# A depthwise convolution whose taps are shared out among three engines: three taps on GpSimd, four on VectorE, and three pairs of accumulator banks in turn

## The edit

The accumulators take three pairs of banks in turn (0 to 5), and the centred strip is written back over the accumulator it comes from, so that banks 4 and 5 are no longer a buffer of their own. GpSimd makes taps 4, 5 and 6: three products and two sums, the sum in one of two buffers by turns, one product buffer. Each product has a second operation, the addition of a zero read from a constant. VectorE adds taps 0 to 3. The strip in SBUF between VectorE and TensorE has one buffer in place of two. Normalization, GELU and offsets are placed later in the lists of their engines: the GELU of a strip stands behind the exponential of the next, the offset matmuls behind the averaging of the strip after the next.

```diff
@@ -42,9 +42,10 @@
 PARTS = 3
 WROWS = PARTS * HALF * SG
 SIDE_TAPS = 3
-DW1_VECTOR, DW2_VECTOR = (4, 5), 6
-DW2_SIDE = (5, 6)
+DW1_VECTOR, DW2_VECTOR = (4, 5), 5
+DW2_SIDE = (4, 5, 6)
 DW2_FIRST = DW2_VECTOR - 1 + len(DW2_SIDE)
+SIDE_STEPS = 2 * len(DW2_SIDE) - 1
 PE_TAPS = 4
 
 
@@ -280,8 +281,9 @@
         r = Region()
         OFF = r.take(H, 16)
         l2at = r.at
-        d_xb, d_rs, d_y = (r.take(2, STRIP) for _ in range(3))
-        d_sq, d_side, d_tap = (r.take(STRIP) for _ in range(3))
+        d_rs, d_y = (r.take(2, STRIP) for _ in range(2))
+        d_xb, d_sq, d_tap = (r.take(STRIP) for _ in range(3))
+        d_side = r.take(2, STRIP)
         r.at = l2at
         a_side = r.take(SIDE_TAPS, 2, STRIP)
         r.at = l2at
@@ -452,9 +454,9 @@
 
         def d2_acc(c):
 
-            return banks(2 * (c % 2))
-
-        IN, CEN, VAR = banks(6), banks(4), banks(6)
+            return banks(2 * (c % 3))
+
+        IN, VAR = banks(6), banks(6)
         OFFS = PSUM[:, 6, 0:8 * 16].rearrange("p (r g) -> p r g", r=8)
 
         @block.sync
@@ -1088,11 +1090,11 @@
 
         def d1_part_done(pair, c, j):
 
-            return pair * (NS * 5) + (c * 2 + j + 1)
+            return pair * (NS * (2 + SIDE_STEPS)) + (c * 2 + j + 1)
 
         def d2_side_done(pair, c, j):
 
-            return pair * (NS * 5) + (NS * 2 + c * 3 + j + 1)
+            return pair * (NS * (2 + SIDE_STEPS)) + (NS * 2 + c * SIDE_STEPS + j + 1)
 
 
         @block.vector
@@ -1538,12 +1540,12 @@
                         else:
                             dve.wait_ge(d2_tap, d2_taps_done(pair_d2, c, j - 1))
                         if j == DW2_VECTOR - 2:
-                            dve.wait_ge(d1_part, d2_side_done(pair_d2, c, 2))
-                            dve.tensor_tensor(d2_acc(c), d2_acc(c), d_side, ALU.add).then_inc(d2_tap, 1)
+                            dve.wait_ge(d1_part, d2_side_done(pair_d2, c, SIDE_STEPS - 1))
+                            dve.tensor_tensor(d2_acc(c), d2_acc(c), d_side[:, c % 2, :], ALU.add).then_inc(d2_tap, 1)
                         elif j == DW2_VECTOR - 1:
-                            if c >= 2:
-                                dve.wait_ge(d2_cen, half_done(pair_d2, c - 2, 1))
-                            add_tap(dve, c, j - 1, XBASE, "dw_w", d2_acc(c), d_xb[:, c % 2, :]).then_inc(d2_tap, 1)
+                            if c >= 1:
+                                dve.wait_ge(d2_cen, half_done(pair_d2, c - 1, 1))
+                            add_tap(dve, c, j - 1, XBASE, "dw_w", d2_acc(c), d_xb).then_inc(d2_tap, 1)
                         else:
                             add_tap(dve, c, j, XBASE, "dw_w", d2_acc(c), d2_acc(c)).then_inc(d2_tap, 1)
 
@@ -1551,7 +1553,7 @@
                     dve.wait_ge(d2_rs, strip_done(pair_d2, c))
                     if c >= 2:
                         dve.wait_ge(d2_off, strip_done(pair_d2, c - 2))
-                    dve.scalar_tensor_tensor(out=d_y[:, c % 2, :], in0=CEN, scalar=CENDW, in1=d_rs[:, c % 2, :],
+                    dve.scalar_tensor_tensor(out=d_y[:, c % 2, :], in0=d2_acc(c), scalar=CENDW, in1=d_rs[:, c % 2, :],
                                              op0=ALU.add, op1=ALU.mult).then_inc(d2_y, 1)
 
                 def offsets(c):
@@ -1561,13 +1563,14 @@
                                       ALU.add).then_inc(d2_o, 1)
 
                 for c in range(NS):
-                    taps(c, 0, 4)
+                    taps(c, 0, 3)
+                    if c >= 3:
+                        offsets(c - 3)
+                    taps(c, 3, DW2_VECTOR)
                     if c >= 1:
                         normal(c - 1)
-                    if c >= 2:
-                        offsets(c - 2)
-                    taps(c, 4, DW2_VECTOR)
                 normal(NS - 1)
+                offsets(NS - 3)
                 offsets(NS - 2)
                 offsets(NS - 1)
 
@@ -1708,17 +1711,23 @@
                 settle(pool)
                 pool.memset(PAD[:, XBASE + H:XBASE + H + 1, :], 0.0).then_inc(border, 1)
                 for c in range(NS):
-                    if c >= 1:
-                        pool.wait_ge(d2_tap, d2_taps_done(pair, c - 1, DW2_VECTOR - 2))
+                    if c >= 2:
+                        pool.wait_ge(d2_tap, d2_taps_done(pair, c - 2, DW2_VECTOR - 2))
                     if c == NS - 1:
                         pool.wait_ge(border, pair * 3 + 3)
                     settle(pool)
-                    for to, j in zip((d_side, d_tap), DW2_SIDE):
+                    for n, j in enumerate(DW2_SIDE):
                         dy, dx = TAPS[j]
-                        pool.tensor_scalar(rows8(to), strip(c, XBASE, dy, dx), vc("dw_w", j), None, ALU.mult).then_inc(d1_part, 1)
-                    pool.wait_ge(d1_part, d2_side_done(pair, c, 1))
-                    settle(pool)
-                    pool.tensor_tensor(d_side, d_side, d_tap, ALU.add).then_inc(d1_part, 1)
+                        if n >= 1 and (c >= 1 or n >= 2):
+                            pool.wait_ge(d1_part, d2_side_done(pair, c, 2 * n - 2) if n >= 2 else
+                                         d2_side_done(pair, c - 1, SIDE_STEPS - 1))
+                            settle(pool)
+                        pool.tensor_scalar(rows8(d_tap if n else d_side[:, c % 2, :]), strip(c, XBASE, dy, dx), vc("dw_w", j),
+                                           cs("zero")[:, 0:1], ALU.mult, ALU.add).then_inc(d1_part, 1)
+                        if n >= 1:
+                            pool.wait_ge(d1_part, d2_side_done(pair, c, 2 * n - 1))
+                            settle(pool)
+                            pool.tensor_tensor(d_side[:, c % 2, :], d_side[:, c % 2, :], d_tap, ALU.add).then_inc(d1_part, 1)
                 sample_and_scan_pool(pool, pair)
 
                 pool.wait_ge(sc_x, (pair + 1) * NT + CREDIT)
@@ -1919,6 +1928,11 @@
                     act.wait_ge(d1_tap, d1_taps_done(pair, c, DW1_VECTOR[c % 2] - 1))
                     act.activation(strip(c, XBASE), rows8(d1_acc(c)), ACT.Silu, bias=vc("conv2d_b")).then_inc(d1_act, 1)
 
+                def gelu(c):
+                    act.wait_ge(d2_y, strip_done(pair, c))
+                    act.activation(d_y[:, c % 2, :], d_y[:, c % 2, :], ACT.Gelu, bias=vc("dw_ln_b"),
+                                   scale=vc("dw_ln_g")).then_inc(d2_g, 1)
+
                 for c in range(NS):
                     act.preload_act_table_set("natural_log_exp_and_others")
                     for h in range(2):
@@ -1926,7 +1940,7 @@
                         act.wait_ge(d2_cen, half_done(pair, c, h))
                         if c >= 1:
                             act.wait_ge(d2_var, half_done(pair, c - 1, h))
-                        act.activation(d_sq[:, half], CEN[:, half], ACT.Square, bias=CENDW).then_inc(d2_sq, 1)
+                        act.activation(d_sq[:, half], d2_acc(c)[:, half], ACT.Square, bias=CENDW).then_inc(d2_sq, 1)
                     for h in range(2):
                         half = slice(h * CH, (h + 1) * CH)
                         act.wait_ge(d2_var, half_done(pair, c, h))
@@ -1936,9 +1950,9 @@
                     act.wait_ge(d2_ln, half_done(pair, c, 1))
                     act.activation(d_rs[:, c % 2, :], d_rs[:, c % 2, :], ACT.Exp, scale=-0.5).then_inc(d2_rs, 1)
                     act.preload_act_table_set("gelu_and_others")
-                    act.wait_ge(d2_y, strip_done(pair, c))
-                    act.activation(d_y[:, c % 2, :], d_y[:, c % 2, :], ACT.Gelu, bias=vc("dw_ln_b"),
-                                   scale=vc("dw_ln_g")).then_inc(d2_g, 1)
+                    if c >= 1:
+                        gelu(c - 1)
+                gelu(NS - 1)
                 sample_and_scan_act(act, pair)
 
                 group_norm(pair * 4 + 3)
@@ -2229,7 +2243,7 @@
 
                 def offsets(c):
                     pe.wait_ge(d2_g, strip_done(pair, c))
-                    pe.wait_ge(d2_ln, half_done(pair, min(c + 1, NS - 1), 0))
+                    pe.wait_ge(d2_ln, half_done(pair, min(c + 2, NS - 1), 0))
                     for y in range(8):
                         ins = pe.matmul(OFFS[:, y, :], d_y[:, c % 2, y * W:(y + 1) * W],
                                         WOFF[:, :, :, :].rearrange("p a s g -> p (a s g)"), start=True, stop=True)
@@ -2239,23 +2253,25 @@
                 taps(1)
                 for c in range(NS):
                     pe.wait_ge(d2_tap, d2_taps_done(pair, c, DW2_VECTOR - 1))
-                    if c >= 1:
-                        pe.wait_ge(d2_y, strip_done(pair, c - 1))
                     for h in range(2):
                         half = slice(h * CH, (h + 1) * CH)
-                        pe.matmul(CEN[:, half], cs("center"), d_xb[:, c % 2, half], start=True, stop=True).then_inc(d2_cen, 1)
+                        pe.matmul(d2_acc(c)[:, half], cs("center"), d_xb[:, half], start=True,
+                                  stop=True).then_inc(d2_cen, 1)
```

(15 more changed lines are left out.)

## The program it belongs to

```python
x1 = _dwconv(xc, dw_w, dw_b)                       # second depthwise convolution
x1 = gelu(_layer_norm(transpose(x1, (0, 2, 3, 1)), dw_ln_g, dw_ln_b))   # over the 64 channels
offset = x1 @ off_w.T + off_b

def _layer_norm(x, g, b):
    m = x.mean(-1, keepdims=True)
    v = ((x - m) ** 2).mean(-1, keepdims=True)
    return (x - m) * rsqrt(v + EPS) * g + b
```

## Baseline

| what | value |
|---|---|
| time, median of 3 runs | 2653.6 us (2649.0 to 2656.2) |
| profiled execution, its own time | 2660.74 us |
| its span in the profile | 2658.9 us |
| TensorE matmul (PE) busy | 2269.0 us, 85% |
| VectorE (DVE) busy | 1941.6 us, 73% |
| ScalarE (ACT) busy | 1465.0 us, 55% |
| GpSimd (POOL) busy | 1338.2 us, 50% |
| granted TensorE clock, share of full | 0.934 |

### Its profile

The page is one execution under the profiler, slowest core; times in us unless marked ns, Lnnn a source line. Parts: engine busy times, 40 slices in busy tenths (PEclk is TensorE's granted clock), DMA queues, the critical chain, the costliest instruction groups (busy, mean ns, idle before and its releaser), DMA issues.

```text
span 2658.9 us, 29311 instructions
## 1 busy us (share of the span) xinstructions
PE 2269.0 (85%) x7799; PEld 1160.2 (44%) x7799; DVE 1941.6 (73%) x3324; ACT 1465.0 (55%) x2268; POOL 1338.2 (50%) x1159
## 2 busy tenths in 40 slices
PE   3898869898978999997988977889799699999888
PEld 2397535343433333332336864444344333333333
DVE  5556746698958888885755667567899488888754
ACT  1743523586755666663355346328677366666532
POOL 2231019477847766662322300566788367766432
PEclk9988879899979999998997988899999699999989
DMA  4000453400000010014810009241000000001144
GB/s 173 1 1 0 165 205 98 162 1 0 1 1 1 18 31 16 17 32 124 237 39 1 0 1 325 89 136 80 0 1 1 3 17 16 17 22 27 49 120 119
DMA packets 131749, 155.96 MB, mean 59 GB/s; under 512 B 4951, under 2 KB 107743, under 8 KB 128247
## 3 DMA queue, kind: packets, MB, share of 16 engines
q1 hardware_dynamic: 131575, 154.00, 19.0%
HBM read 81.69 MB, written 72.29 MB: 58 GB/s over the span
## 4 chain that ended last, share of the span: by engine, by line
PE 50%; DVE 24%; issue 11%; ACT 7%; DMA 3%; POOL 2%; SPq 1%; DVEq 1%; ACTq 0%; POOLq 0%
PE PSUM L2190 7%; PE PSUM L701 7%; PE PSUM L2011 4%; DVE BIG L818 3%; DVE BIG L843 3%; PE PSUM L1018 3%; PE PSUM L2246 3%; PE PSUM L1031 3%; PE PSUM L2054 3%; PE PSUM L2252 2%; PE PSUM L2068 2%; PE PSUM L1059 2%; PE PSUM L2210 2%; DVE BIG L850 2%; DVE PSUM L825 2%
## 5 line engine op out<-in xcount | busy, mean ns | idle before, releaser
L818 DVE TENSOR_TENSOR BIG<-PSUM,BIG 128x512 f32<-128x512 f32 x576 | 378.6, 685 | 120.1 <-PE PSUM L1018 75.1
L918 POOL TENSOR_TENSOR BIG<-BIG 128x512 f32<-128x512 f32 x256 | 325.4, 1271 | 189.4 <-DVE BIG L864 169.1
L1082 DVE SCALAR_TENSOR_TENSOR PSUM<-BIG,VECS,PSUM 128x1024 f32<-128x1024 f32 x240 | 309.1, 1288 | 40.0 <-PE PSUM L2011 33.6
L2011 PE MATMUL PSUM<-BIG,WDW 128*128 128x512 f32 x576 | 263.4, 604 | 10.8 <-ACT BIG L1920 10.8
L742 POOL TENSOR_TENSOR BIG<-TOEP,BIG 128x384 f32<-128x384 f32 x84 | 97.2, 1183 | 343.0 <-DVE BIG L1484 343.0
L1018 PE MATMUL PSUM<-BIG,CSTS 128*128 128x512 f32 x512 | 267.6, 604 | 0.0
L1012 PE MATMUL PSUM<-BIG,SELB 120*128 120x512 bf16 x576 | 211.7, 388 | 34.2 <-DVE BIG L818 25.6
L1718 POOL TENSOR_SCALAR BIG<-BIG,VECS 128x1024 f32<-128x1024 f32 x64 | 181.2, 2842 | 51.1 <-DVE PSUM L1542 51.1
L2190 PE MATMUL PSUM<-BIG 128*128 128x381 f32 (+1 forms) x576 | 190.0, 494 | 15.2 <-DVE BIG L749 15.2
L2011 PEld LDWEIGHTS PSUM<-BIG,WDW 128*128 128x128 f32 x576 | 108.0, 192 | 140.4 <-issue 126.3
L1012 PEld LDWEIGHTS PSUM<-BIG,SELB 120*128 120x128 bf16 x576 | 55.7, 97 | 246.1 <-DVE BIG L818 150.0
(11 more groups left out here) (362 smaller groups left out, 5351.3 us busy)
## 6 DMA issues: line engine op xcount, KB each, us to landing
spill<-X SPq DMA_DIRECT2D x18, 1024.0 KB, 6.0
back_spill<-BIG SPq DMA_DIRECT2D x32, 576.0 KB, 3.4
X<-x SPq DMA_DIRECT2D x32, 512.0 KB, 8.1
rows_spill<-X SPq DMA_DIRECT2D x64, 256.0 KB, 3.9
out<-BIG SPq DMA_DIRECT2D x64, 256.0 KB, 3.6
BIG<-rows_spill SPq DMA_DIRECT2D x28, 512.0 KB, 5.1
X<-back_spill SPq DMA_DIRECT2D x14, 896.0 KB, 11.6
BIG<-fc SPq DMA_DIRECT2D x8, 1024.0 KB, 9.6
```

What stands on the lines that cost most here:

```text
L818: dve.tensor_tensor(img(o), img(PSUM[:, (k + q) % 2, :]), pch(c, XBASE, dy, dx), ALU.mult).then_inc(df_p, 1)
L918: pool.tensor_tensor(XS[:, k, :], XS[:, k, :], product_buffer(q), ALU.add).then_inc(df_add, 1)
L1082: return dve.scalar_tensor_tensor(out=rows8(to), in0=strip(c, base, dy, dx), scalar=vc(weights, j), in1=rows8(acc), op0=ALU.mult, op1=ALU.add)
L2011: ins = pe.matmul(img(acc[:, h * CH:(h + 1) * CH]), w[:, j - stored, :], strip(c, base, dy, dx)[:, h * ROWS:(h + 1) * ROWS, :], start=(j = ...
```

## Expected

A ring of waits of 9.81 us a strip bounds the kernel, then TensorE at 9.1 to 9.36. Savings of 19 us less 7 for starts and ends give 12 to 14 off 2653.6: 2641 us, range 2630 to 2652.

## Timing with the edit

New time over old: 0.9954, so close to no change.

The changed kernel takes 2642.5 us (median of 5 runs, 2639.7 to 2646.8) against 2653.6 us: a ratio of 0.9954, 95% interval 0.9936 to 0.9972. Run again beside other kernels it took 2640.1 us against 2659.5, a ratio of 0.9936 (0.9920 to 0.9951). It is faster, by 0.3 to 0.8%.

The account below looks back on a forecast made before the run.

Parts of the forecast that it names:

- ring of waits: Second depthwise stage: waits between engines, not one engine, were said to set the 9.81 us a strip takes.
- TensorE becomes the limit: Strips of the second depthwise stage: after the change TensorE sets the pace, 9.36 us at most, 9.1 by estimate.
- the lighter VectorE and the free banks together: Each strip: VectorE loses a 1.29 us tap, about 8.0 left; the third bank pair takes the scale wait off its path.
- A product with an added zero costs 1.20 us on GpSimd, not 2.84: GpSimd's taps: a product with a second operation costs 1.20 us, as the first stage's scale and shift; 8.9 us a strip.
- The rival: GpSimd's products: the shifted padded-image read costs the 2.84 us; 13.8 us a strip, about 2790 us; chance of slower 0.11.
- The first side sum comes 0.7 us later: Start of the stage: the first side sum from GpSimd is ready after 8.9 us against 8.2.
- The tail with two offset rounds in series costs 3 us: End of the stage: two offset rounds in series replace one 4.78 us wait, about 3 us more at the low clock.
- the saving over the 15 distances of a pair: Between centrings of successive strips: about 0.65 us saved each over 2 x 15 distances, 19 us.
- the sum of 12 to 14 us: Whole kernel: strip saving of 19 us against 7 us for starts and ends, 12 to 14 us off 2653.6.
- lower end of 0.45 us a strip: Strips of the second depthwise stage: the smallest saving in the claimed 0.45 to 0.7 us a strip.

## Looking back

### Why the prediction was right

The forecast was 2641 us, and the changed kernel took 2642.5 against 2653.6. The main cause: before, each strip was tied to the one ahead by a ring of waits of 9.81 us. VectorE had to normalize a strip before it added the side sum and last tap of the next, and the normalization waited 0.61 us for ScalarE's exponential. The third pair of banks lets normalization come after the last tap. That ring no longer sets the pace, TensorE's own 9.09 us a strip become the limit, and with 16 strips in each of two pairs the two stages shrink by 18.7 us. The runs separate it: the banks and the order alone, with all five taps left on VectorE and two plain products on GpSimd, took 2639.1 us against 2658.2 (stages 17.4 us shorter). The tap alone, in the old banks and order, took 2662.4 us against 2658.2, with strips still 9.8 us apart. The third pair of banks and the new order were only run together; that the order needs the banks is read from the program.

Point by point:

- **TensorE becomes the limit, at 9.1 us a strip if the centring matmuls start before the matmuls of the taps are through, at most 9.36 us if they do not.** Right: 9.09 us, and in the steady middle the chain that ended last holds TensorE alone.
- **The forecast gave the lighter VectorE and the free banks together as reasons.** It was right that VectorE's wait for the normalization scale (the exponential) goes away by the banks. What it did not say is that the tap was outside the ring: taken away alone, it turned into a longer wait for the exponential, 1.94 us instead of 0.61. With the banks, leaving the fifth tap on VectorE makes a strip 9.13 us in place of 9.09.
- **A product with an added zero costs 1.20 us on GpSimd, not 2.84.** Right: 1.20 us, read from another stage's multiply-and-add of the same size. The rival was that the shifted read of the padded image costs the 2.84. It is out: the same reads took 1.20 us with the zero and 2.84 without it. Without it the changed kernel took 2793.5 us in one run; the forecast for this case was about 2790. The Trainium skill, "Perfetto Trace Analysis", section "GPSIMD Engine Instruction", holds the span of a GpSimd instruction in a profile to be unreliable and asks for start-to-start spacing or the clock on the wall. By that rule the numbers stand here: two products in a row start 1.18 us apart in the new form and 2.82 in the plain one, and the plain ones set strips 13.76 us apart.
- **The first side sum comes 0.7 us later.** Right: the first centring moved from 11.0 to 11.7 us after the stage opens. With the banks, five taps on VectorE and only two products in the new form it comes at 7.7 us, and that kernel took 2635.3 us against 2658.2.
- **The tail with two offset rounds in series costs 3 us.** Right, a little high: 2.4 us in the first pair, 3.1 in the second (14.6 to 17.7 us from the last centring to the reduction).
- **The term that was mis-sized is the saving over the 15 distances of a pair.** The forecast had 0.65 us each, 19 us in both pairs; the profile has 13.1 and 12.5 us, 25.6 in all. A steady distance gave 0.72, from 9.81 to 9.09. The start was left out: before, the first centring ran slow (its four matmuls in 3.78 us, not 1.98), and the next came 11.3 us after it. With three pairs of banks the first two distances together take 17.8 us in place of 21.1, in either pair, and the last is 8.65. That the ring passed the slow centring on is argued, as no run isolates it. So the sum of 12 to 14 us should have been 18 to 19. (The forecast's own lower end of 0.45 us a strip would have given 6 to 7 us; its sum leaves it out.)
- **That 11.1 us came out, near the forecast 12.6, is in part luck.** The stages gave 18.7 us in the profiles, and the rest of the kernel took 4.7 us longer in the changed kernel's. The second comparison gave 17 us by its ratio, and there the kernel before took 2659.5 us, not 2653.6.

What stays open: in the same rounds the kernel with the banks and the new order, but with five taps on VectorE and two plain products on GpSimd, was 5.3 us faster than the whole change, with stages equal within 0.2 us. The difference lies in stretches whose instructions are the same in both, in matmuls at a lower granted clock: after the last stage the same 1456 took 503.3 us at 0.97 of full and 509.5 at 0.95. What set the clock is not known.

### What to carry to other kernels

Walk the ring before you lighten an engine: work that runs beside the ring buys only a longer wait, while one more buffer that takes a step out of it can buy all that the next limit allows. Here the next limit was 9.09 us on TensorE and 9.13 on VectorE, so a tap moved besides gave 0.04 us a strip. Count the first rounds and the last wait on their own: here the first two rounds together gave 3.4 us and the end cost 2.4 to 3.1, where a steady round gave 0.72.

### What the runs showed of the hardware

On GpSimd a product of 128 x 1024 float32 values with one value per partition took 2843 ns without a second operation, and 1200 ns with the addition of a zero from a second such operand. Input, output and place in the kernel were the same in the changed kernel with and without that zero. The form with one operation is dearer than the sum of two tensors (2351 to 2360 ns). The Trainium skill, "GPSIMD Engine Reference", section 4.1, "Engine selection", has operations with two inputs about twice as slow as on VectorE and those with one input near line rate. For the sum the traces agree (2.36 us against VectorE's 1.23, whose other operand lies in PSUM). For the product they agree only with the added zero: 1.20 us is near the 1.23 to 1.28 us that VectorE takes for an operation on as many values, 2.84 us is not.
